# Two multiplies on GpSimd: twelve of 64 softmax tiles normalised by a two-tensor multiply

**Profile.** One profiled execution on the slowest core, in us unless ns is written; L12 is line 12 of the kernel. 1 busy time (PEld: TensorE's weight loads), 2 busy tenths in 40 slices (PEclk: granted clock), 3 DMA queues, 4 the chain that ended last, 5 costly groups with the idle time before them and its releaser, 6 DMA issues.

```text
span 300.6 us, 4365 instructions
## 1 busy us (share of the span) xinstructions
PE 285.2 (95%) x1582; PEld 239.4 (80%) x1582; DVE 236.7 (79%) x411; ACT 190.4 (63%) x348; POOL 215.8 (72%) x99
## 2 busy tenths in 40 slices
PE   4968899999999998998999999899999999999995
PEld 3657788888888887885888888778888888888885
DVE  3658878787877899999877889999878687886642
ACT  3678676867857766555656765556657656766551
POOL 5399989797998879495685877647665766577730
PEclk9999999999999999999999999999999999999999
DMA  6100201010000000000000000001010101001012
GB/s 183 27 0 2 70 2 37 0 35 0 2 1 2 0 0 3 1 0 2 0 0 2 0 0 2 0 1 38 0 35 2 35 0 37 0 0 37 0 37 70
DMA packets 10708, 5.00 MB, mean 17 GB/s; under 512 B 1728, under 2 KB 10688, under 8 KB 10688
## 3 DMA queue, kind: packets, MB, share of 16 engines
q1 hardware_dynamic: 10480, 4.66, 5.6%
q10 hardware_dynamic: 144, 0.07, 0.1%
q0 software_dynamic: 64, 0.00, 0.0%
HBM read 2.63 MB, written 2.10 MB: 16 GB/s over the span
## 4 chain that ended last, share of the span: by engine, by line
PE 75%; DVE 13%; POOL 6%; ACT 3%; DMA 1%; issue 1%; ACTq 0%; DVEq 0%
PE y L815 24%; PE scores L775 23%; PE pT L790 14%; PE aux L752 6%; POOL probs L387 5%; DVE neg_max L654 3%; DVE pT_lo L667 2%; ACT probs L470 2%; PE aux L733 2%; PE aux L729 2%; PE aux L697 1%; DVE rstd L501 1%; DMA x_in<-in_x_dram 1%; PE scores L815 1%; POOL r_lo L371 1%; DVE wv_n L581 1%
## 5 line engine op out<-in xcount | busy, mean ns | idle before, releaser
L387 POOL TENSOR_SCALAR probs<-probs,inv_sum 128x1024 f32<-128x1024 f32 x64 | 182.5, 2854 | 70.0 <-DVE inv_sum L672 69.9
L654 DVE TENSOR_REDUCE neg_max<-scores 128x1 f32<-128x1024 f32 x64 | 78.0, 1218 | 22.6 <-PE scores L775 22.3
L667 DVE TENSOR_TENSOR pT_lo<-pT,pT_hi 128x512 fp32r<-128x512 f32 x128 | 81.8, 680 | 9.3 <-ACT pT_hi L464 9.3
L464 ACT ACTIVATE pT_hi<-pT 128x512 fp32r<-128x512 f32 x128 | 69.2, 595 | 18.7 <-PE pT L790 18.7
L470 ACT ACTIVATE probs<-scores,neg_max 128x1024 f32<-128x1024 f32 x64 | 71.9, 1124 | 9.3 <-DVE neg_max L654 9.2
L790 PE MATMUL pT<-ident,probs 128*128 128x128 f32 x512 | 66.7, 273 | 4.2 <-POOL probs L387 4.2
L790 PEld LDWEIGHTS pT<-ident,probs 128*128 128x128 f32 x512 | 59.0, 141 | 11.0 <-POOL probs L387 5.6
L815 PE MATMUL y<-pT_hi,v_hi 128*128 128x512 f32 (+1 forms) x128 | 54.6, 427 | 2.1 <-DVE r_lo L592 1.1
L775 PE MATMUL scores<-k_hi,q_hi 128*128 128x512 f32 x128 | 51.3, 401 | 0.1
L775 PE MATMUL scores<-k_lo,q_hi 128*128 128x512 f32 x128 | 50.4, 394 | 0.0
L775 PE MATMUL scores<-k_hi,q_lo 128*128 128x512 f32 x128 | 49.9, 390 | 0.0
(11 more groups left out here) (147 smaller groups left out, 292.3 us busy)
## 6 DMA issues: line engine op xcount, KB each, us to landing
x_in<-in_x_dram SPq DMA_DIRECT2D x8, 256.0 KB, 2.9
out_dram<-o_tok SPq DMA_DIRECT2D x7, 256.0 KB, 2.3
out_dram<-o_tok SPq DMA_DIRECT2D x2, 128.0 KB, 1.8
w_in<-in_L_conv_w_qkv_dram SPq DMA_DIRECT2D x1, 192.0 KB, 3.1
w_in<-in_L_conv_wq_dram ACTq DMA_DIRECT2D x1, 64.0 KB, 2.8
w_in<-in_L_conv_wk_dram SPq DMA_DIRECT2D x1, 64.0 KB, 3.5
w_in<-in_L_conv_wv_dram SPq DMA_DIRECT2D x1, 64.0 KB, 3.0
w_in<-in_L_conv_wp_dram SPq DMA_DIRECT2D x1, 64.0 KB, 2.7
```

Source lines behind the costliest of these rows:

```text
L387: nc.gpsimd.tensor_scalar(pr[:], pr[:], inv_sum[:, n:n + 1], None, ALU.mult).then_inc(probs_ready, 1)
L464: nc.scalar.activation(pT_hi[g % 2][:, PER * half:PER * (half + 1), P * q:P * (q + 1)], pT[half][:], ACT.Copy).then_inc(pT_hi_ready[half], 1)
L654: nc.vector.tensor_reduce(neg_max[:, n:n + 1], scores[n % 2][:], AX.X, ALU.max, negate=True).then_inc(max_ready, 1)
L667: nc.vector.tensor_tensor(pT_lo[g % 2][:, rows, cols], pT[half][:], pT_hi[g % 2][:, rows, cols].bitcast(F32), ALU.subtract).then_inc(pT_lo ...
```

**Old kernel.**

- median of 3 runs: 303.12 us
- profiled execution, its own time: 302.41 us
- its span: 300.6 us, granted clock 1.000
- TensorE busy (matmul): 285.2 us, 95%
- VectorE busy: 236.7 us, 79%
- GpSimd busy: 215.8 us, 72%
- ScalarE busy: 190.4 us, 63%
- normalising multiply on GpSimd (L387): 64 of 128x1024, 182.5 us busy, mean 2854 ns
- `r_lo` subtraction on GpSimd (L371): 14 of 128x512, 18.0 us busy, mean 1285 ns
- TensorE's transposes (L790) waiting for GpSimd: 4.2 us
- chain that ended last: PE 75%, DVE 13%, POOL 6%, ACT 3%

**Computes.**

```python
x: (4, 32, 32, 128) f32            # N = 1024 tokens, C = 128

# layer 0
q, k, v = x @ wq + bq, x @ wk + bk, x @ wv + bv
attn = softmax(q @ k.T * C ** -0.5)         # 1024 x 1024 for each image
x = (attn @ v) @ wp + bp + x

# layer 1
h = group_norm(x, gamma, beta)              # over tokens and the 4 channels of a group
q, v, k = split(h @ w_qkv + b_qkv, 3)
attn = softmax(scale * q @ k.T)
out = (attn @ v) @ w_out + b_out + x
```

**Patch.** For tiles 0 to 7 and 60 to 63 the multiply by the reciprocal of the row sum is no longer `tensor_scalar` with a per-partition scalar, but `tensor_tensor` whose second operand is that one column, repeated along the 1024 columns. Tiles 8 to 59 stay as they were. `TILES` is 8, `SLOTS` is 64 and `PER` is 4. Values, order and semaphores are the same.

```diff
                 pool.wait_ge(inv_ready, n + 1)
                 pr = probs[n % PBUFS]
-                nc.gpsimd.tensor_scalar(pr[:], pr[:], inv_sum[:, n:n + 1], None, ALU.mult).then_inc(probs_ready, 1)
+                if n < TILES or n >= SLOTS - PER:
+                    nc.gpsimd.tensor_tensor(pr[:], pr[:], inv_sum[:, n:n + 1].to_broadcast([P, N]),
+                                            ALU.mult).then_inc(probs_ready, 1)
+                else:
+                    nc.gpsimd.tensor_scalar(pr[:], pr[:], inv_sum[:, n:n + 1], None, ALU.mult).then_inc(probs_ready, 1)
                 if n in values_at:
```

**Predicted.** TensorE was taken to bound the kernel nearly everywhere, except where it waits for GpSimd in the first image. Five shorter multiplies gain 1.55 to about 1.96 us: 303.12 less 1.7 gives 301.4 us, range 300.7 to 303.0 us.

**Outcome.** Run time went down by 1.4%.

The changed kernel took 298.09 us (median of 5 runs, 297.75 to 298.97), beside 302.87 us (302.03 to 303.21, 5 runs) for the kernel before: a ratio of 0.9857, interval 0.9833 to 0.9881, so 4.8 us faster by the medians. The profiled execution took 297.75 us, its span is 296.0 us, 4.6 us shorter than before. Forecast were 301.4 us and at the least 300.7 us.

A forecast was written before the change was run, and what follows sets the result against it.

The forecast's parts named there:

- the first image: Start of the kernel, up to tile 4: GpSimd runs without pause and TensorE waits for it four times, 4.2 us in total.
- the gain is made by tile 4: Five shorter multiplies lie ahead of tile 4's transposes: 1.55 us to about 1.96 us gained, carried to the end.
- tiles 5 to 7 add nothing: After tile 4's transposes, tiles 5 to 7 have slack, so their shorter multiplies give nothing more.
- the last four give nothing: At the end, the last multiply is over at 290.16 us; TensorE reaches its transposes at 291.45 us, without a wait.
- the price of the new multiply: On GpSimd: twice the 1.26 us subtraction, 2.52 us or a little less, so each multiply 0.31 to 0.4 us shorter.
- a risk on the slow side: GpSimd reads the repeated column slower: 0.3 us more per multiply, five add 1.5 us, 304.6 us; chance of slower 0.13.
- five times the saving: Up to tile 4's transposes: five multiplies at 0.31 us saved each give 1.55 us.
- the last wait of 0.76 us: TensorE's wait ending at 32.49 us: all it can still lose after three shorter multiplies bring tile 2 forward by 1.2 us.

**Why the prediction was right in its direction and wrong in its size.**

**The main cause.** The kernel became faster because GpSimd keeps each of the first five tiles 0.96 us less (1897 ns for 2854 ns), and TensorE, which sets the time nearly everywhere else, was waiting for four of these five tiles: 4.2 us in four waits before, 0.5 us in one wait after. Counted from the first multiply, the transposes of tile 4 came 3.80 us earlier and the end 3.84 us earlier. With the new multiply on tiles 0 to 4 alone the kernel took 298.91 us beside 302.25 us, and had the same 282.2 us from the first multiply to the end as with all twelve. With an idle multiply of 1.04 us put ahead of each of the five, the 4.3 us of waits were back and the kernel took 303.51 us: the length counts, not the form.

**What was foreseen and held.** That the first image is the stretch that counts, that the gain is made by tile 4, that tiles 5 to 7 add nothing, and that the last four give nothing. With the new multiply on the first eight tiles it took the same 282.2 us from the first multiply to the end as on the first five. With the last four alone the kernel took 302.84 us beside 302.25 us, and 286.0 us from the first multiply to the end, as before the change. The slack at the end was in the trace beforehand: TensorE came to the last tile 1.29 us after it was ready (291.45 - 290.16), and 2.26 us after the change (286.89 - 284.63).

**The step that failed: the price of the new multiply.** No row of the kernel before had a multiply by a repeated column, and the prediction took its price as twice that of the 512-column subtraction with two dense operands, 2.52 us or a little less, so a saving of 0.31 to 0.4 us per tile. Measured were 1.90 us, a saving of 0.96 us. The pricing was nearly right for what it priced: with a dense tile of ones as the second operand the multiply took 2.38 us, 0.14 us under that estimate, and the kernel 299.87 us. The other 0.48 us per tile come from the repeated column, with operation, length and output in place all the same. The prediction had named the repeated column (one column read again and again with a step of zero) as a risk on the slow side alone; it should have stood as a chance on the fast side as well, and then the range could not have ended at 300.7 us.

The Trainium skill, "GPSIMD Engine Reference", section "3.1 Elementwise — side-by-side cycle accounting", puts a two-tensor add at about 2.6 cycles per element, at a clock of 1.2 GHz, and says that this figure "is the **two-input** RD-port floor (RD0/RD1 time-multiplex), not loop overhead". For 1024 columns an estimate by it is 2.2 us: the dense multiply here, 2.38 us, stands near it, while the one with the repeated column, 1.90 us, lies under it. A form that has one dense operand to read instead of two would fit that; the runs show what it costs, not what GpSimd reads.

**The sum with the right term.** The prediction held that the gain is five times the saving until three savings and the last wait of 0.76 us are used up. With 0.96 us this gives 3 x 0.96 + 0.76 = 3.6 us, and the trace has 3.8 us; with the 0.47 us of the dense operand it gives 2.2 us, and the trace has 2.3 us. The small rest is in the last term: the recorded wait of 0.76 us understates what the transposes of tile 4 could gain on those of tile 3, which was 0.89 us (3.88 us apart before, 2.99 us after). The mechanism was right, and one term of it, the saving per tile, was mis-sized by a factor of 2.4 to 3.1.

**The rest of the first comparison.** The medians of that comparison differ by 4.8 us and the stretch behind the first multiply by 3.8 us. In the profiled pair 0.76 us lie ahead of the first multiply and are no gain of the change: full clock was first granted to TensorE at 7.39 us there and at 8.99 us in the kernel before, and until then its 512-column matmuls follow each other 0.43 us apart instead of 0.23 us. In another run of the very same changed program it was granted at 10.28 us, and the first multiply came at 15.04 us instead of 13.80 us. Run again beside the kernel before, the change was 3.6 us faster (298.72 beside 302.28 us). What sets the moment of the rise is not shown, only that it differs between runs of one program.

**What to carry to other kernels.**

Price an operation by its operands too, and not by its element count and engine alone: where no row has the form, say so, and let the range be open on both sides. Before a faster instruction is counted, look where the bounding engine waits for it; here five of 64 multiplies carried the whole gain, and it ended where the bounding engine ran out of waits. Where the start of a program wanders, compare traces from a common event on, and let the medians say only what is above that wandering; the spacing of equal matmuls shows TensorE's pace where no grant of the clock is recorded yet.

**What the runs showed of the hardware that was not expected.**

- GpSimd's multiply of 128x1024 in fp32, in place: 2.85 us as `tensor_scalar` with a per-partition scalar, 2.38 us as `tensor_tensor` with a dense second operand, 1.90 us as `tensor_tensor` with one column repeated. The form that names its second operand as a scalar is the slowest, 0.95 us behind the one that repeats the same column.
- A multiply of 128x512 by a repeated column, not in place, took 1.04 us, a little more than half of the 1.90 us.
- The start of this program differs by over a microsecond from run to run, with the moment at which TensorE is first granted full clock: at 7.39 us in one run of the changed kernel and at 10.28 us in another, with the first multiply at 13.80 and 15.04 us. Ahead of it 512-column matmuls started 0.43 us apart, behind it 0.23 us, although the profile's views print a clock of 1.00 for both.
